# An AdaLN block with a state-space scan and routed experts: order of the batches, where b1 lies, and where x2 is added

**Trace summary.** One profiled execution on the slowest core, in us unless ns is written; L12 is line 12 of the kernel. 1 busy time (PEld: TensorE's weight loads), 2 busy tenths in 40 slices (PEclk: granted clock), 3 DMA queues, 4 the chain that ended last, 5 costly groups with the idle time before them and its releaser, 6 DMA issues. The chain is left out here.

```text
span 241.5 us, 4552 instructions
## 1 busy us (share of the span) xinstructions
PE 165.5 (69%) x1033; PEld 137.8 (57%) x1033; DVE 125.5 (52%) x465; ACT 114.1 (47%) x387; POOL 83.6 (35%) x114
## 2 busy tenths in 40 slices
PE   0818795871785687288469770890399999999920
PEld 0514652760673666278358760890399889898910
DVE  4957956898989977554474710231023333333320
ACT  2197478546634424335668520541045555655410
POOL 5830001003733720374113674342014343434340
PEclk9999997798599557755999997799579999999985
DMA  3799008300320465345226674675377777777200
GB/s 92 178 294 226 2 0 249 102 0 34 148 84 34 156 175 163 107 156 167 87 88 197 208 233 150 172 241 189 110 184 206 220 211 209 220 221 217 85 0 0
DMA packets 29730, 35.09 MB, mean 145 GB/s; under 512 B 4032, under 2 KB 22518, under 8 KB 29704
## 3 DMA queue, kind: packets, MB, share of 16 engines
q1 hardware_dynamic: 26176, 25.98, 39.3%
q0 software_dynamic: 3296, 8.43, 9.5%
q10 hardware_dynamic: 232, 0.40, 0.6%
HBM read 22.69 MB, written 10.46 MB: 137 GB/s over the span
## 5 line engine op out<-in xcount | busy, mean ns | idle before, releaser
L448 POOL DMA_INDIRECT out_x<-outb,grow x39 | 38.5, 986 | 74.1 <-DVE outb L1226 71.4
L582 ACT ACTIVATE hid<-bank,b1t 128x128 f32<-128x128 f32 x156 | 44.5, 370 | 41.3 <-PE bank L820 21.3
L839 PE MATMUL bank<-W2s,hid 128*128 x312 | 48.4, 301 | 9.7 <-ACT hid L582 8.7
L820 PE MATMUL bank<-hTt,w1t 128*128 128x128 f32 x312 | 45.1, 292 | 10.2 <-ACT hid L582 6.9
L442 POOL DMA_INDIRECT rows<-pay,dest x32 | 33.1, 1034 | 51.3 <-DVE pay L1159 42.5
L839 PEld LDWEIGHTS bank<-W2s,hid 128*128 128x128 f32 x312 | 40.7, 203 | 12.7 <-issue 10.2
L820 PEld LDWEIGHTS bank<-hTt,w1t 128*128 128x128 f32 x312 | 41.5, 207 | 11.0 <-issue 11.0
L1221 DVE SCALAR_TENSOR_TENSOR y<-bank,grow 128x128 f32<-128x128 f32 x39 | 13.7, 351 | 63.5 <-PE bank L839 42.7
L808 PE MATMUL bank<-ident,grow 128*128 128x128 f32 x39 | 11.7, 300 | 13.7 <-DMA grow<-rows 9.8
L574 ACT COPY hTt<-bank 128x128 f32<-128x128 f32 x39 | 10.7, 273 | 18.0 <-PE bank L808 15.6
L525 ACT ACTIVATE sq<-bank 128x128 bf16<-128x128 f32 x32 | 8.4, 277 | 17.4 <-PE bank L705 17.4
(11 more groups left out here) (215 smaller groups left out, 242.7 us busy)
## 6 DMA issues: line engine op xcount, KB each, us to landing
w1t<-in_L_ffn_W SPq DMA_DIRECT2D x39, 256.0 KB
grow<-rows SPq DMA_DIRECT2D x39, 193.0 KB
x<-in_L_attn_u SPq DMA_DIRECT2D x4, 512.0 KB, 5.7
W2s<-in_L_ffn_W SPq DMA_DIRECT2D x8, 256.0 KB, 5.2
pay<-modb SPq DMA_DIRECT2D x4, 512.0 KB, 5.4
rows<-blank SPq DMA_DIRECT2D x8, 193.0 KB
out_x<-outb,grow POOLq DMA_INDIRECT x39
rows<-pay,dest POOLq DMA_INDIRECT x32
```

The costliest lines, as they stand in the source:

```text
L448: nc.gpsimd.indirect_dma_start(out_rows, bass.IndirectOffsetOnAxis(ap=grow[j % GROW][:, TOK:TOK + 1].bitcast(I32), axis=0), outb[j % NOUT] ...
L582: i = nc.scalar.activation(hid[j % 2][:, k, :], pre_bank(j)[:, k * P:(k + 1) * P], ACT.Silu, bias=b1t[j % NB1][:, k:k + 1])
L820: i = nc.tensor.matmul(pre_bank(j)[:, k * P:(k + 1) * P], w1t[j % NW1][:, k * P:(k + 1) * P], hTt[j % 2][:, :], start=True, stop=True)
L839: i = nc.tensor.matmul(y_bank(j)[:, 0:DM], hid[j % 2][:, k, :], W2s[:, bass.ds(e, 1), k, :].rearrange("p o d -> p (o d)"), start=False, st ...
```

**Timings so far.**

| what | value |
|---|---|
| time, median of 3 (lowest to highest) | 245.39 us (243.49 to 248.08) |
| the profiled execution: its time, its span | 243.47 us, 241.5 us |
| busy PE / PEld | 165.5 / 137.8 us (69% / 57%) |
| busy DVE / ACT / POOL | 125.5 / 114.1 / 83.6 us (52% / 47% / 35%) |
| granted TensorE clock, mean | 0.862 |
| moved by DMA | 35.09 MB, mean 145 GB/s |

**Computes.**

```python
h = layernorm(x) * (1 + ca) + sa
x = x + ga * (layernorm(u + scan(h) @ C.T + D * h) * gamma + beta)  # u is h; scan: complex diagonal recurrence
h = layernorm(x) * (1 + cb) + sb
p = softmax(h @ Wg + bg)                     # 8 experts
e = argmax(p)                                # one expert per token
y = (silu(h @ W1[e] + b1[e]) @ W2[e] + b2[e]) * p[e]
x = x + gb * y                               # the x before it is called x2 below
```

**Patch.**

- The router's work on batch 1 (choose, shift, ranks, weight) moves ahead of the scan of batch 2, and the first list of tiles behind that scan. The normalisation of batch 3 moves with it.
- W1 and the transposed b1 are copied once into one array in device memory, `w1b`; a tile's load brings both. VectorE's copy of b1 per tile (`bias1`) goes. There are 4 such buffers instead of 3, and a load waits for the Silu of the tile before in that buffer instead of for its up-matmul.
- x2 is no longer part of a row (258 floats instead of 386). It stays in `x`, is stored to the output, and the scatter adds the expert's part to it in memory. `finish` is one operation instead of two.
- SyncE and TensorE read the tiles' experts and rows four at a time into registers, and SyncE the ends of the blanks.
- Rows are loaded 5 tiles ahead instead of 4.
- On ScalarE, the Ln and Exp of batch 3's second normalisation and of batch 2's weights come before the first Silu; those of batch 3's third normalisation and weights stand in one block behind the Silu of tile 5, between two table loads.
- TensorE starts tile 0 before the mix of batch 3, does the gate of batch 3 at tiles 5 and 6 and its count at tile 8.

```diff
-    ALONE = 6
-    X2, WGT, TOK, GB = DM, 2 * DM, 2 * DM + 1, 2 * DM + 2
+    ALONE = 7
+    WGT, TOK, GB = DM, DM + 1, DM + 2
     ROW = GB + DM
-    GROW, NW1, NB1, NOUT = 8, 3, 4, 6
+    GROW, AHEAD, NW1, NOUT = 8, 5, 4, 6
+    WB = DH + HC
...
+            sp.dma_start(w1b[:, :, 0:DH], W1).then_inc(w1b_out, 16)
+            sp.wait_ge(b1c_ready, 1)
+            sp.dma_start(w1b[:, :, DH:WB].rearrange("e p k -> p e k"), b1c[:, :, :]).then_inc(w1b_out, 16)
...
+            def store_x2(g):
+
+                sp.wait_ge(x2_ready, 2 * g + 2)
+                sp.dma_start(out[g].rearrange("(t p) d -> p t d", p=P),
+                             x[:, g * TPG:(g + 1) * TPG, :]).then_inc(x2_out[g], 16)
...
             def load_w1(j):
 
-                sp.wait_ge(tiles_ready, list_of(j))
+                if j not in tile_expert:
+                    read_tiles(j)
+                if j == 0:
+                    sp.wait_ge(w1b_out, 32)
                 if j >= NW1:
-                    sp.wait_ge(pre_ps, j - NW1 + 1)
-                e = sp.value_load(etile_i[0:1, j:j + 1], min_val=0, max_val=NE - 1)
-                sp.dma_start(w1t[j % NW1][:, :], W1[bass.ds(e, 1), :, :].rearrange("o d h -> (o d) h")
+                    sp.wait_ge(hid_ready, j - NW1 + 1)
+                sp.dma_start(w1t[j % NW1][:, :], w1b[bass.ds(tile_expert[j], 1), :, :].rearrange("o d h -> (o d) h")
                              ).then_inc(w1_in[j % NW1], 16)
...
-            def fill_after(e):
-
-                r = sp.value_load(tot_i[0:1, e:e + 1], min_val=0, max_val=NE * CAP - P)
-                sp.dma_start(rows[bass.ds(r, P), :], blank[:, :]).then_inc(filled, 16)
-
+            def fill_ends():
+
+                sp.wait_ge(ends_ready, 1)
+                for lo in range(0, NE, 4):
+                    _, end = nc.values_load_multi_w_load_instructions(
+                        tot_i[0:1, lo:lo + 4], engines=[mybir.EngineType.SP], min_val=0, max_val=NE * CAP - P)
+                    for r in end:
+                        sp.dma_start(rows[bass.ds(r, P), :], blank[:, :]).then_inc(filled, 16)
+
+            for g in range(2):
+                store_x2(g)
             for j in range(NW1):
                 load_w1(j)
-            for j in range(4):
+            for j in range(AHEAD):
                 load_rows(j)
             for j in range(NT):
                 if j + NW1 < NT:
                     load_w1(j + NW1)
-                if j + 4 == NB:
-                    sp.wait_ge(ends_ready, 1)
-                    for e in range(NE):
-                        fill_after(e)
-                if j + 4 < NT:
-                    load_rows(j + 4)
+                if j == 3:
+                    store_x2(2)
+                if j == 10:
+                    store_x2(LAST)
+                if j + AHEAD == NB:
+                    fill_ends()
+                if j + AHEAD < NT:
+                    load_rows(j + AHEAD)
...
                 nc.gpsimd.indirect_dma_start(
                     out_rows, bass.IndirectOffsetOnAxis(ap=grow[j % GROW][:, TOK:TOK + 1].bitcast(I32), axis=0),
-                    outb[j % NOUT][:, :], None, bounds_check=NTOK - 1, oob_is_err=False).then_inc(stored[j % NOUT], 16)
+                    outb[j % NOUT][:, :], None, bounds_check=NTOK - 1, oob_is_err=False,
+                    compute_op=ALU.add).then_inc(stored[j % NOUT], 16)
...
             turn_tile(0)
+            spread2(LAST, 0)
             turn_tile(1)
+            spread2(LAST, 1)
+            exponentials(LAST - 1)
+            rstd_2(LAST)
+            nc.scalar.preload_act_table_set(SILU_TANH)
             silu_tile(0)
             turn_tile(2)
             silu_tile(1)
-            turn3(LAST)
-            turn_tile(3)
-            nc.scalar.preload_act_table_set(LOG_EXP)
-            rstd_3(LAST)
-            scale3(LAST, range(TPH))
-            silu_tile(2)
-            turn_tile(4)
-            scale3(LAST, range(TPH, TPG))
-            silu_tile(3)
-            for j in (4, 5):
-                turn_tile(j + 1)
-                silu_tile(j)
-            nc.scalar.preload_act_table_set(LOG_EXP)
-            exponentials(LAST)
-            for j in range(6, NT):
+            for j in range(2, NT):
                 if j + 1 < NT:
                     turn_tile(j + 1)
                 silu_tile(j)
+                if j == 4:
+                    turn3(LAST, (0,))
+                if j == 5:
+                    turn3(LAST, (1,))
+                    nc.scalar.preload_act_table_set(LOG_EXP)
+                    rstd_3(LAST)
+                    scale3(LAST)
+                    exponentials(LAST)
+                    nc.scalar.preload_act_table_set(SILU_TANH)
...
             turn_tile(0)
+            turn_back(LAST)
+            up(0)
+            mix(LAST, 0)
             turn_tile(1)
-            up(0)
+            mix(LAST, 1)
             count(LAST - 1)
...
+            down(0)
+            turn_tile(2)
+            up(1)
+            down(1)
+            for j in range(2, NT):
+                if j + 1 < NT:
+                    turn_tile(j + 1)
+                if j == 5:
+                    turn2(LAST, (0,))
+                if j == 6:
+                    turn2(LAST, (1,))
+                    gate(LAST)
+                if j == 8:
+                    count(LAST)
+                up(j)
+                down(j)
...
-                V.scalar_tensor_tensor(y2[j % 2][:, :], y_bank(j)[:, 0:DM], grow[j % GROW][:, WGT:WGT + 1],
-                                       grow[j % GROW][:, GB:ROW], ALU.mult, ALU.mult).then_inc(y_read, 1)
-                dve.wait_ge(y_read, j + 1)
                 if j >= NOUT:
                     dve.wait_ge(stored[j % NOUT], 16 * (j // NOUT))
-                V.tensor_tensor(outb[j % NOUT][:, :], y2[j % 2][:, :], grow[j % GROW][:, X2:X2 + DM],
-                                ALU.add).then_inc(outb_ready, 1)
+                V.scalar_tensor_tensor(outb[j % NOUT][:, :], y_bank(j)[:, 0:DM], grow[j % GROW][:, WGT:WGT + 1],
+                                       grow[j % GROW][:, GB:ROW], ALU.mult, ALU.mult).then_inc(outb_ready, 1)
...
+            scan_block(1)
+            choose(0)
+            shift(0)
+            ranks(0)
+            weight(0)
+            residual(1)
+            ln2(1)
+            ln3(1)
+            ln1(3)
+            residual(2)
+            choose(1)
+            ln1_end(3)
+            shift(1)
+            ranks(1)
+            weight(1)
+
+            scan_block(2)
+            tile_list(1, 0, NA)
+            ln2(2)
+            ln3(2)
+
+            scan_block(LAST)
+            choose(2)
+            shift(2)
+            ranks(2)
+            weight(2)
+            residual(LAST)
+            tile_list(2, NA, NB)
+            finish(0)
+            ln2(LAST, (0,))
+            finish(1)
+            ln2(LAST, (1,))
+            finish(2)
+            ln3(LAST)
+            finish(3)
+            finish(4)
+            choose(LAST)
+            finish(5)
+            shift(LAST)
+            ranks(LAST)
+            weight(LAST)
+            finish(6)
+            tile_list(LAST, NB, NT)
```

More of the change, by code:

```diff
@@ L39 @@
 LOG_EXP = "natural_log_exp_and_others"
+SILU_TANH = "silu_and_others"
 SKIP = 1 << 30
@@ L57, in adaln_block @@
     LAST = NG - 1
-    ALONE = 6
-    X2, WGT, TOK, GB = DM, 2 * DM, 2 * DM + 1, 2 * DM + 2
+    ALONE = 7
+    WGT, TOK, GB = DM, DM + 1, DM + 2
     ROW = GB + DM
-    GROW, NW1, NB1, NOUT = 8, 3, 4, 6
+    GROW, AHEAD, NW1, NOUT = 8, 5, 4, 6
+    WB = DH + HC
+    PAD = -NA % 4
     GW = DM + NE
@@ L76, in adaln_block @@
         rows = nc.dram_tensor("rows", (NE * CAP, ROW), F32).ap()
+        w1b = nc.dram_tensor("w1b", (NE, P, WB), F32).ap()
         out_rows = out.rearrange("b l d -> (b l) d")
@@ L143, in adaln_block @@
         sm3 = sb("sm3", [P, 2, 12, TPG])
-        sm2 = sb("sm2", [P, 2, 4, TPG])
+        sm2 = sb("sm2", [P, 2, 5, TPG])
         xn = sb("xn", [P, 2, TPG, DM])
@@ L179, in adaln_block @@
         tot_i = sb("tot_i", [P, NE], I32)
-        etile_i = sb("etile_i", [P, NT], I32)
-        row0_i = sb("row0_i", [P, NT], I32)
+        etile_i = sb("etile_i", [P, NT + PAD], I32)
+        row0_i = sb("row0_i", [P, NT + PAD], I32)
         grow = [sb(f"grow{i}", [P, ROW]) for i in range(GROW)]
-        w1t = [sb(f"w1t{i}", [P, DH]) for i in range(NW1)]
-        b1t = [sb(f"b1t{i}", [P, HC]) for i in range(NB1)]
+        w1t = [sb(f"w1t{i}", [P, WB]) for i in range(NW1)]
         hTt = [sb(f"hTt{i}", [P, P]) for i in range(2)]
         hid = [sb(f"hid{i}", [P, HC, P]) for i in range(2)]
-        y2 = [sb(f"y2{i}", [P, DM]) for i in range(2)]
         outb = [sb(f"outb{i}", [P, DM]) for i in range(NOUT)]
@@ L197, in adaln_block @@
         gb_out, filled = sem("gb_out"), sem("filled")
+        x2_out = [sem(f"x2_out{g}") for g in range(NG)]
+        b1c_ready, w1b_out = sem("b1c_ready"), sem("w1b_out")
         placed = [sem(f"placed{g}") for g in range(NG)]
```

(235 more changed lines are left out.)

12 lines of the change are left out of this document (removed).

**After the run.** The edit cost 10.2% of the run time.

The changed kernel takes 275.59 us (median of 10, 269.87 to 277.67) against 248.0 us (median of 10, 243.49 to 250.1): a ratio of 1.102, 95% interval 1.088 to 1.116. It is slower by a tenth. The profiled execution took 276.86 us with a span of 275.1 us, near the top of its range of 7.8 us, while that of the kernel before, at 243.47 us, was as short as the shortest of its ten: a difference of a few us between two profiles can come from the executions and not from the kernels.

What follows compares the result with a forecast made beforehand. The prediction took TensorE to set the pace of the expert phase and counted savings in its waits before the third list: 3 + 2 + 7 - 1 = 11 us, from 245.4 to 234 us, range 225 to 243.

Steps and rivals of the forecast that it cites:

- The step that failed: Expert phase: TensorE sets the pace at 2.3 us a tile; matmuls unchanged, so 39 tiles cost at least 90 us.
- The rival named: Expert tiles: slow adding scatters free row buffers late, TensorE waits 0.4 us or more a tile, 251 us; slower given 0.10.
- The wait for b1 ahead of the first Silu: Tile 0: its Silu stood 3.47 us behind VectorE's copy of b1; with b1 in the weight tile, 3 us won.
- The block of Ln, scalings and Exp behind tile 5: ScalarE after tile 5: one block of 6 to 7 us, against 2.6 us from fewer table loads; net 2 us booked.
- The third list: TensorE's 9.82 us wait for its rows falls to about 3 us through four-register loads and more lead; 7 us won.
- The tail: End of the kernel, after the last scatter is issued: adding in memory may lengthen it by 1 us.

**Why the prediction was wrong.**

The prediction said 234 us, in a range of 225 to 243, with a chance of 0.10 for slower; measured were 275.59 us against 248.0.

**The step that failed** is the first: that TensorE sets the pace of the expert tiles at about 2.3 us each and that, since the change leaves the matmuls alone, this pace stays. The matmuls are the same, but not their order. In the kernel before, TensorE took the up matmuls of a tile ahead of the down matmuls of the tile before, so that ScalarE's Silu ran beside them. The change put the down of a tile straight behind its own up. TensorE then waits 1.16 us in each tile for that tile's Silu, and a tile takes 3.47 us instead of 2.25. This is the main cause: with only the old order put back into the changed kernel it took 235.26 us, 40.3 us less, and with only the new order put into the kernel before, for 32 of the 39 tiles, that kernel went from 248.37 to 277.68 us. The two lines `up(j)` and `down(j)` stood in the diff; the prediction read the rows of a busy TensorE as a property of the engine's work, where they were a property of the order.

**The rival named** was that adding scatters free the buffers late, at 251 us. It was the wrong mechanism: with plain scatters instead of adding ones, which leaves x2 out of the output, the changed kernel took 281.5 us, at 3.48 us a tile, and with the old order the adding scatters kept up with 2.25 us a tile.

**The other terms of the sum** can be read in the kernel with the old order put back, whose 235.26 us lies close to the 234 us that the sum gave. They are not all of the booked size:

- The wait for b1 ahead of the first Silu, booked as 3 us: that Silu starts at 101.59 instead of 102.23 us, so 0.6 us is left of it. In two other kernels with the same program up to there it starts at 100.27 (the changed kernel) and 102.74 us (plain scatters), so the gain is not clear of the spread between executions. The wait went, but ScalarE's work for batch 3 ahead of it comes later: the Ln of its second normalisation starts at 99.74 us instead of 96.02.
- The block of Ln, scalings and Exp behind tile 5, 6 to 7 us: 6.8 us from its table load at 122.62 to the next Silu at 129.39. Right in size; the net gain of 2 us that was booked with it cannot be read off by itself.
- The third list, 7 us, from a wait of about 3 us: the wait of TensorE fell from 9.82 to 5.00 us, 4.8 us. No row stood behind the 3 us. The blank fills took 5.46 us to issue instead of 8.20, 2.7 us less, and started 5.5 us earlier, at 153.94 instead of 159.44. Tile 17 starts 8.2 us earlier, 164.80 instead of 172.99.
- The tail, 1 us longer: 11.0 us from the last down to the end of the span instead of 10.1.

From tile 17 to the last down it took 55.2 us (164.80 to 219.97) instead of 58.4, which the sum did not have. So the spans: 8.2 + 3.2 - 0.9 = 10.5 us, 241.5 to 231.0. The total of this kernel came near the sum partly by luck: terms that were booked too high were made up by others.

**The clock** added to the loss. In the changed kernel the granted clock has stretches at the lower of the two levels (1.2 instead of 2.4 GHz): around 183 to 194 us, behind a wait of 1.81 us for rows, eight down matmuls took 2.07 us instead of 1.15 and two tiles came 5.31 us apart (downs at 183.55 and 188.86). From 200 to 260 us, however, the clock was granted in full, and the 1.16 us of wait were there all the same. TensorE was busy 175.5 us over the span for 1033 matmuls; with the old order it was busy 165.4 us for the same 1033. So of the 44.1 us between the two spans (275.1 and 231.0) 10.1 are longer matmuls and 34.0 are idle time. As an estimate from these figures, the clock adds about 10 us and the waits make the rest; other executions of the changed kernel, with a mean granted clock of up to 0.878 instead of 0.845, have less of the first.

The Trainium skill, page Perfetto Trace Analysis, section Optimization Strategy, says of a gap that repeats on the engine that should be saturated that it can mean too few buffers for the next tile. Here the measurement decides otherwise: the gap of 1.16 us repeats in nearly each tile, and it went away with the order of two calls, with buffers and banks left as they were.

**What to carry to other kernels.**

An engine that is always busy may be so because its program runs one stage ahead: before taking its pace over into a sum, write down for both versions the order of calls on that engine within one tile, and ask of each wait whether other work stands between the request and the wait. A diff that rewrites a loop for its early iterations can rewrite all later ones with it. And a repeated gap of one length in front of the same operation can come from the order in the program, as it did here: name the producer that it waits for, and look for what could be put in between.

**What the runs showed of the hardware.**

- An indirect scatter that adds in memory kept GpSimd busy 1.57 us for 128 rows instead of 0.99 us, and the packets on GpSimd's queue rose from 3296 to 7152; with plain scatters in the changed kernel they were 2784. At 2.25 us a tile this was still not on the path.
- Loading four registers at a time did not make the eight blank fills quick: 5.46 to 5.65 us to issue, where one load each had taken 8.20 us.
- Stalls of ScalarE that the trace puts down to "remote" appear in every version, at other places and lengths (the longest 8.24 us before, 4.69 us after, 9.55 us with plain scatters). VectorE has such stalls too, in all versions but the changed kernel as it is, and the long ones of both engines can end together (at 150.37 and 150.47 us before, at 165.64 and 165.61 us with plain scatters). What they are no run here shows.
